# Grouped attention: value and output biases as one row added to x, keys projected with queries, and constants loaded in the setup

**Profile.** How to read it: one execution, slowest core, us unless ns; L and a number is a source line. 1 busy time by engine, 2 the same in 40 slices (tenths; PEclk the granted TensorE clock), 3 DMA queues, 4 the chain that set the end, 5 groups by cost and what they waited for, 6 DMA issues and landing times. The chain is left out here.

```text
span 1745.6 us, 33313 instructions
## 1 busy us (share of the span) xinstructions
PE 1584.3 (91%) x10768; PEld 1268.7 (73%) x10768; DVE 1103.5 (63%) x2458; ACT 844.4 (48%) x2326; POOL 736.9 (42%) x908
## 2 busy tenths in 40 slices
PE   4999969999999998999968988889999999878887
PEld 1556658888888886888845555479999999766776
DVE  3566647777777775555445565545556555589996
ACT  1344437777777776322224444445555555432221
POOL 3576715555455553232222222103333333357775
PEclk8999979999999999999979999989999999999998
DMA  5000020000000000000030000020000000000000
GB/s 220 1 0 0 0 85 3 4 2 3 3 2 3 3 2 21 1 1 1 1 121 1 0 0 0 1 88 8 8 7 7 6 4 2 1 3 13 9 12 13
DMA packets 15401, 28.74 MB, mean 16 GB/s; under 512 B 1489, under 2 KB 11986, under 8 KB 14546
## 3 DMA queue, kind: packets, MB, share of 16 engines
q1 hardware_dynamic: 15314, 27.63, 4.4%
HBM read 25.53 MB, written 2.10 MB: 16 GB/s over the span
## 5 line engine op out<-in xcount | busy, mean ns | idle before, releaser
L1272 POOL TENSOR_TENSOR weights_even<-weights_even,cross_reciprocal 128x512 f32<-128x512 f32 x64 | 67.0, 1047 | 256.5 <-DVE cross_reciprocal L1390 256.5
L845 POOL TENSOR_TENSOR weights_odd_early<-weights_odd_early,cross_reciprocal 128x512 f32<-128x512 f32 x64 | 66.6, 1040 | 199.0 <-DVE cross_reciprocal L976 199.0
L1317 ACT ACTIVATE weights_even<-bank,cross_shift 128x128 f32<-128x128 f32 x256 | 90.5, 366 | 102.0 <-DVE cross_shift L1382 102.0
L1039 PEld LDWEIGHTS bank<-ident,weights_odd_early 128*128 128x128 f32 x768 | 94.4, 142 | 44.8 <-issue 32.8
L1039 PE MATMUL bank<-ident,weights_odd_early 128*128 128x128 f32 x768 | 116.1, 274 | 1.7 <-DVE weights_odd_early L959 1.2
L2060 DVE TENSOR_REDUCE grouped_maxima<-bank 128x4 bf16<-128x512 f32 x128 | 82.3, 685 | 54.9 <-PE bank L2126 54.8
L885 ACT ACTIVATE weights_odd_early<-bank,cross_shift,cross_q_rms 128x128 f32<-128x128 f32 x256 | 113.5, 455 | 2.2 <-DVE cross_shift L953 2.2
L1974 ACT ACTIVATE grouped_probs<-bank 128x512 f32<-128x512 f32 x128 | 67.6, 600 | 84.9 <-PE bank L2144 84.9
L1611 POOL TENSOR_TENSOR mlp_low_inner<-mlp_inner,mlp_high_inner 128x512 fp32r<-128x512 f32 x36 | 48.4, 1345 | 125.9 <-ACT mlp_high_inner L1652 125.9
L1380 DVE TENSOR_REDUCE cross_maxima<-bank 128x4 f32<-128x512 f32 x64 | 44.2, 690 | 82.1 <-PE bank L1487 81.9
L367 POOL TENSOR_TENSOR causal_masked_maxima<-causal_maxima,causal_constants 128x512 bf16<-128x512 bf16 x64 | 67.7, 1079 | 63.2 <-DVE causal_maxima L492 63.1
(11 more groups left out here) (305 smaller groups left out, 5354.6 us busy)
## 6 DMA issues: line engine op xcount, KB each, us to landing
weights_odd_early<-in_weights SPq DMA_DIRECT2D x2, 3072.0 KB, 13.7
weights_even<-in_weights SPq DMA_DIRECT2D x2, 2560.0 KB, 11.9
weights_even<-in_weights SPq DMA_DIRECT2D x2, 1732.0 KB, 8.9
weights_odd_late<-in_weights SPq DMA_DIRECT2D x2, 1536.0 KB, 8.6
x<-in_x SPq DMA_DIRECT2D x4, 512.0 KB, 5.8
out<-mx_result SPq DMA_DIRECT2D x16, 128.0 KB, 1.7
weights_even<-in_weights SPq DMA_DIRECT2D x2, 512.0 KB, 8.7
cross_context<-in_context SPq DMA_DIRECT2D x16, 64.0 KB, 1.8
```

The costliest lines, as they stand in the source:

```text
L1039: last = pe.transpose(bank[:, j * P:(j + 1) * P], source, core.ident[:, :])
L1272: pool.tensor_tensor(probs[x], probs[x], reciprocal[x][:, :].unsqueeze(2).to_broadcast([P, JOBS, P]), ALU.mult).then_inc(probs_divided, 1)
L1317: last = act.activation(probs[x][:, j, :], bank_scores[x][:, j * P:(j + 1) * P], ACT.Exp, scale=SCALE, bias=shift[x][:, j:j + 1], accum_ou ...
```

**Starting point.**

- time before, median of 3 (lowest to highest): 1745.27 us (1742.03 to 1745.61)
- the profiled execution's own time: 1747.42 us
- its span: 1745.6 us
- PE busy over the span: 1584.3 us (91%)
- DVE busy: 1103.5 us (63%)
- ACT busy: 844.4 us (48%)
- POOL busy: 736.9 us (42%)
- PE busy, 1000 to 1028 us, inside the grouped attention: 24.79 of 28 us
- granted clock in that stretch: 1.00
- first to last start of the score matmuls (L2126): 888.2 to 1117.9 us

**Computes.**

```python
def _L1_attn_ref(x, Wq, bq, Wk, bk, Wv, bv, Wo, bo):
    D_MODEL, H, G = (256, 32, 8)
    D_K = D_MODEL // H
    GROUP_SIZE = H // G
    Bsz, Sln, _ = x.shape
    Q = (x @ Wq + bq).reshape(Bsz, Sln, H, D_K).transpose(0, 2, 1, 3)
    K = (x @ Wk + bk).reshape(Bsz, Sln, G, D_K).transpose(0, 2, 1, 3)
    V = (x @ Wv + bv).reshape(Bsz, Sln, G, D_K).transpose(0, 2, 1, 3)
    Qg = Q.reshape(Bsz, G, GROUP_SIZE, Sln, D_K)
    scores = jnp.einsum('bgmqd,bgkd->bgmqk', Qg, K) / jnp.sqrt(jnp.float32(D_K))
    attn = jax.nn.softmax(scores, axis=-1)
    out = jnp.einsum('bgmqk,bgkd->bgmqd', attn, V)
    out = out.reshape(Bsz, H, Sln, D_K).transpose(0, 2, 1, 3).reshape(Bsz, Sln, D_MODEL)
    return out @ Wo + bo
```

**Change tried.** The value bias and the output bias are no longer added on TensorE for every batch. At the layer's start, one row, `bv @ Wo + bo`, is made on all partitions and kept in SBUF, and Pool adds it to x of each batch after that batch has been normalised. The keys of batch t + 1 are projected together with its queries, early in step t; the values follow in a phase of their own. The step of every engine gets a new order, with waits that go with it. The constants of three layers (gains, the grouped attention's columns and row, the mask) are loaded at the end of the setup's transfers instead of at the start of each layer.

```diff
--- before.py
+++ after.py
...
@@ -200,6 +209,10 @@
                 if c == 0:
                     sp.dma_start(core.ident[:, :], ident_dram).then_inc(ident_loaded, 16)
             load_weights(sp, core, 0, weights[0])
+            sp.dma_start(core.gains[:, :], dram["gains"]).then_inc(core.constants_loaded, 16)
+            sp.dma_start(core.grouped_columns[:, :], dram["grouped_columns"]).then_inc(core.constants_loaded, 16)
+            sp.dma_start(core.grouped_row[:, :], dram["grouped_row"]).then_inc(core.constants_loaded, 16)
+            sp.dma_start(core.mask[:, :], dram["mask"]).then_inc(core.constants_loaded, 16)
 
         @block.gpsimd
         def _(pool):
...
@@ -801,7 +814,6 @@
         @block.sync
         def _(sp):
             layer.clear_last_layers_semaphores(sp)
-            sp.dma_start(gains[:, :], dram["gains"]).then_inc(small_loaded, 16)
 
             def load(b, s):
                 sp.wait_ge(out_filled, nonneg(GROUPS * (b - 1)))
...
@@ -1246,7 +1257,6 @@
         @block.sync
         def _(sp):
             layer.clear_last_layers_semaphores(sp)
-            sp.dma_start(mask[:, :], dram["mask"]).then_inc(small_loaded, 16)
 
             def load(p, s):
                 sp.wait_ge(layer.hT_filled, nonneg(BOTH * (p - 1)))
...
@@ -1879,11 +1889,12 @@
         wq, wk, wo = (region[:, k * EC * EMBED:(k + 1) * EC * EMBED].rearrange("p (c n) -> p c n", c=EC)
                       for k in range(3))
         wv = region[:, 3 * EC * EMBED:3 * EC * EMBED + EC * GROUPS * D].rearrange("p (c n) -> p c n", c=EC)
-        columns = sbuf("columns", [P, 2 * EC + PER])
+        columns = core.grouped_columns
         bias_q, bias_k = columns[:, 0:EC], columns[:, EC:2 * EC]
-        own = columns[:, 2 * EC:]
-        rows = sbuf("rows", [1, GROUPS * D + EMBED])
-        bias_v, bias_o = rows[:, 0:GROUPS * D], rows[:, GROUPS * D:GROUPS * D + EMBED]
+        own = columns[:, 2 * EC:2 * EC + PER]
+        bias_v = columns[:, 2 * EC + PER:]
+        bias = sbuf("bias", [P, EMBED])
+        wide_bias = sbuf("wide_bias", [P, EC, P])
         qT = sbuf("qT", [P, EC, P])
         qT_bf = [sbuf(f"qT_bf{s}", [P, EC, P], BF16) for s in range(2)]
         q_own = [sbuf(f"q_own{s}", [P, EC, PER, P]) for s in range(2)]
...
@@ -1927,8 +1940,6 @@
         @block.sync
         def _(sp):
             layer.clear_last_layers_semaphores(sp)
-            sp.dma_start(columns[:, :], dram["grouped_columns"]).then_inc(constants_loaded, 16)
-            sp.dma_start(rows[:, :], dram["grouped_rows"]).then_inc(constants_loaded, 16)
             load_weights(sp, core, n + 1, next_weights)
 
         @block.gpsimd
...
@@ -1957,13 +1968,19 @@
                                               own[:, m:m + 1].unsqueeze(2).to_broadcast([P, EC, P]), ALU.mult)
                 last.then_inc(k_bf_ready, 1)
 
+            def add_bias(b):
+
+                pool.wait_ge(bias_ready, 1)
+                pool.wait_ge(layer.h_ready, b + 1)
+                pool.tensor_tensor(core.batch_x(b), core.batch_x(b), bias[:, :], ALU.add).then_inc(bias_added, 1)
+
             def step(t, s):
                 if batch_there(t + 1):
                     narrow_q(t + 1, 1 - s)
+                    narrow_own_keys(t + 1, 1 - s)
+                    add_bias(t + 1)
                 if batch_there(t - 2):
                     layer.pool_rstd(pool, t - 2, STATISTICS_STEPS)
-                if batch_there(t + 2):
-                    narrow_own_keys(t + 2, s)
             batches(pool, step)
 
         @block.scalar
...
+                    last = act.activation(qT[:, c, :], bank_misc[:, EMBED + c * P:EMBED + (c + 1) * P], ACT.Identity,
                                           bias=bias_q[:, c:c + 1])
                 last.then_inc(q_ready, 1)
 
             def copy_values(b, s):
                 act.wait_ge(constants_ready, 2)
-                act.wait_ge(q_filled, b + 1)
+                act.wait_ge(v_filled, b + 1)
+                act.wait_ge(layer.y_filled, nonneg(b - 2))
                 act.wait_ge(out_filled, nonneg(GROUPS * (b - 1)))
                 act.activation(values_of(s, 0, D),
                                bank_misc[:, EMBED:EMBED + GROUPS * D].rearrange("p (i j d) -> p i j d", i=EC, d=D),
                                ACT.Copy).then_inc(v_ready, 1)
 
             def copy_keys(b, s):
-                act.wait_ge(constants_loaded, 2 * 16)
-                act.wait_ge(k_filled, b + 1)
+                act.wait_ge(core.constants_loaded, CONSTANTS)
+                act.wait_ge(q_filled, b + 1)
                 act.wait_ge(scoresT_filled, nonneg(GROUPS * (b - 1)))
                 act.wait_ge(k_bf_ready, nonneg(b - 1))
                 for c in range(EC):
@@ -2010,7 +2028,7 @@
 
             def copy_hT(b):
                 act.wait_ge(layer.hT_filled, b + 1)
-                act.wait_ge(q_filled, nonneg(b))
+                act.wait_ge(v_filled, nonneg(b))
                 act.activation(layer.hT[:, :, :], bank_misc[:, 0:EMBED].rearrange("p (c t) -> p c t", c=EC),
                                ACT.Copy).then_inc(layer.hT_ready, 1)
 
...
@@ -2020,30 +2038,38 @@
                 act.activation(headsT[:, :, :], bank_misc[:, EMBED:2 * EMBED].rearrange("p (c t) -> p c t", c=EC),
                                ACT.Copy).then_inc(headsT_ready, 1)
 
+            act.wait_ge(core.constants_loaded, CONSTANTS)
+            for c in range(EC):
+                last = act.activation(wide_bias[:, c, :], core.ones[:, :], ACT.Copy, scale=bias_v[:, c:c + 1])
+            last.then_inc(wide_ready, 1)
+            act.wait_ge(bias_filled, 1)
+            act.activation(bias[:, :], bank_misc[:, 0:EMBED], ACT.Copy).then_inc(bias_ready, 1)
+
             def step(t, s):
+                if batch_there(t + 1):
+                    copy_keys(t + 1, 1 - s)
+                    copy_queries(t + 1)
                 if batch_there(t):
-                    exponentials(t, 0, 0)
-                    exponentials(t, 0, 1)
+                    for j in range(SLOTS):
+                        exponentials(t, 0, j)
+                if batch_there(t - 1):
+                    copy_outT(t - 1)
                 if batch_there(t + 1):
-                    copy_queries(t + 1)
                     copy_values(t + 1, 1 - s)
                 if batch_there(t):
-                    exponentials(t, 0, 2)
-                    exponentials(t, 0, 3)
-                if batch_there(t - 1):
-                    copy_outT(t - 1)
-                if batch_there(t):
-                    for j in range(SLOTS):
-                        exponentials(t, 1, j)
+                    exponentials(t, 1, 0)
+                    exponentials(t, 1, 1)
+                if batch_there(t + 2):
+                    if batch_there(t - 1):
+                        act.wait_ge(headsT_filled, t)
+                    copy_hT(t + 2)
                 if batch_there(t - 1):
                     if batch_there(t + 2):
                         act.wait_ge(layer.hT_filled, t + 3)
                     copy_headsT(t - 1)
-                if batch_there(t + 2):
-                    if batch_there(t - 1):
-                        act.wait_ge(headsT_filled, t)
-                    copy_hT(t + 2)
-                    copy_keys(t + 2, s)
+                if batch_there(t):
+                    exponentials(t, 1, 2)
+                    exponentials(t, 1, 3)
             batches(act, step)
 
         @block.vector
...
@@ -2082,6 +2108,9 @@
 
             def update_x(b):
                 dve.wait_ge(layer.y_filled, b + 1)
+                dve.wait_ge(bias_added, b + 1)
+                if batch_there(b + 3):
+                    dve.wait_ge(v_ready, b + 4)
                 dve.tensor_tensor(layer.new_x[:, :], core.batch_x(b), bank_misc[:, 0:EMBED], ALU.add)\
                    .then_inc(layer.x_updated, 1)
 
@@ -2093,11 +2122,12 @@
             def step(t, s):
                 if batch_there(t):
                     row_maxima(t, s, 1, 0)
-                    row_maxima(t, s, 1, 1)
+                if batch_there(t + 2):
+                    layer.dve_normalise(dve, t + 2)
                 if batch_there(t + 1):
                     own_queries(t + 1, 1 - s)
-                if batch_there(t + 2):
-                    layer.dve_normalise(dve, t + 2)
+                if batch_there(t):
+                    row_maxima(t, s, 1, 1)
                 if batch_there(t - 2):
                     update_x(t - 2)
                 if batch_there(t - 1):
...
@@ -2112,7 +2142,14 @@
         @block.tensor
         def _(pe):
             pe.wait_ge(core.weights_loaded[n], 16 * WEIGHT_PARTS)
-            pe.wait_ge(constants_loaded, 2 * 16)
+            pe.wait_ge(core.constants_loaded, CONSTANTS)
+            pe.wait_ge(wide_ready, 1)
+            pe.matmul(bank_misc[:, 0:EMBED], core.ones[0:1, :], core.grouped_row[:, :], start=True, stop=False)
+            for c in range(EC):
```

(102 more changed lines are left out.)

**Predicted.** TensorE was taken to set the grouped stage's pace; 31 us saved over 15 batches, 3 us at the stage's start and 1 us at the cross attentions sum to 35 us: 1745 - 35 = 1710 us, between 1699 and 1727.

**Outcome.** Run time went down by 2.2%.

| | before | after |
|---|---|---|
| time, median (lowest to highest) | 1745.24 us (1742.03 to 1745.61) | 1706.60 us (1706.17 to 1706.94) |
| ratio, 95% interval | | 0.9776 [0.9763, 0.9789] |
| span of the profiled execution | 1745.6 us | 1704.7 us |
| start of the first h of the grouped attention | 877.2 us | 873.4 us |
| first score of the stage | 888.2 us | 887.4 us |

The kernel is 38.6 us faster. In the profiled executions the span fell by 40.9 us. Of that, 3.8 us come ahead of the grouped attention (877.2 to 873.4 us), and 37.7 us between its first h and its last transposed heads (252.8 us before, 215.1 us after); 0.6 us are lost behind it. Inside the stage the two ends differ: from first to last score the stage is 40.3 us shorter (229.7 to 189.4), while from the first h to the first score it is 3.0 us longer (11.0 to 14.0).

A forecast was written before the change was run, and what follows sets the result against it.

The forecast's parts named there:

- The work and the waits on TensorE's path: Grouped stage, per batch: two bias matmuls (0.36 and 0.59 us) and two waits (0.55 and 1.09 us) go, 2.59 us.
- The allowance of 0.5 us a batch for new waits: Grouped stage: 0.5 us a batch kept back for the later x update and lesser waits, leaving 2.1 us saved.
- The start of the stage: Grouped stage's start: 6.8 us wait goes, bias row costs about 2.5 us, longer pipeline filling about 1.5: 3 us saved.
- The cross attentions: Two cross attentions: earlier loads of their constants may give 1 us.
- The strongest way to the other side: Grouped stage: copies, products and narrowing in one chain delay scores 3 us a batch; kernel takes 1752 us; slower 0.03.

**Why the prediction was right, and where it was off.**

**The cause.** The kernel got 38.6 us faster because TensorE's queue sets the pace of the grouped attention (in the middle of the stage it was busy 88% of the time before and 98% after), and the change took both work and waits out of it: a batch went from 14.79 to 12.02 us, and from first to last score the stage went from 229.7 to 189.4 us. The larger part is the order. With the constants moved and the order changed, but the biases left as matmuls, the kernel took 1717.3 us, against 1742.2 with the constants moved alone: 25.0 us. The bias row took another 10.7 us in the new order (to 1706.6), and 10.7 us in the old one (1742.2 to 1731.5). Which part of the new order does it, keys with queries or the new places of the copies and of the values, no run tells apart. The constants took 3.0 us by the medians, with an interval that reaches no difference; the profiles show 1.9 us of it as a shorter wait.

**The work and the waits on TensorE's path: right in size, but one wait had the wrong name.** The prediction took 0.95 us a batch for the two bias matmuls, 0.55 us for a wait on the copied queries and 1.09 us for a wait on the transposed h. With the order alone both waits were gone and a batch took 13.11 us; with the bias row alone both stood as they were and a batch took 14.16 us. The wait of 0.55 us was not for the queries, though. The timeline of the kernel before shows it:

```profile
1018.03 0.62 ACT L1983 ACTIVATE grouped_qT<-bank,grouped_columns 128x128 f32<-128x128 f32 x2 [1.18 <-PE bank L2172]
...
1019.00 0.22 ACT L1991 ACTIVATE grouped_values<-bank 128x64 f32<-128x64 f32 x1 [0.35 <-PE bank L2155]
...
1019.29 0.29 PEld L2204 LDWEIGHTS bank<-grouped_rows,ones 1*128 1x128 f32 x2 [1.43 <-ACT grouped_qT L1983]
```

The code waits there for two copies. That of the queries ended by 1018.66 us, 0.63 us before TensorE went on; that of the values, which itself had waited for TensorE to weigh the values of an earlier batch, ended at 1019.22, 0.07 us before. In the new order the projection of the heads doesn't wait for the copied values, which are copied after it, and that is why this wait went.

**What work is worth when it leaves the path.** The two matmuls' 0.95 us were not worth the same everywhere. In the old order a batch gained 0.63 us (14.79 to 14.16), since a wait of 0.32 us for the copied output came out from behind the bias. In the new order it gained 1.09 us (13.11 to 12.02). Over 15 batches, less the 3.0 and 3.9 us that making the row cost at the start (see below), that would make some 6 and 12 us. The medians give 10.7 us for both, but each of these two differences is uncertain by some 4 to 5 us, an estimate from the intervals of the ratios, so their agreement shows nothing.

**The allowance of 0.5 us a batch for new waits: mis-sized.** The prediction had 2.1 us saved a batch over 15 batches, 31 us. A batch became 2.77 us shorter, and 40.3 us were measured from first to last score, 2.6 us for each of 15.5 batches. Hardly any new wait came: in the middle of the stage TensorE was idle for 3.6 of 175 us. The x update did wait, in seven batches for the copied values (3.3 us in all) and in five for Pool's addition to x (2.6 us), but the scores behind it were issued with next to no delay: 1.04 us behind the start of the group of matmuls ahead, against 0.98 us in the other place of that order. And the 16 matmuls that project keys and queries in one run took 1.89 us where two runs of eight had taken 1.09 us each, which the sum did not have.

**The start of the stage: failed.** The step was that the wait of 6.8 us for the row of biases goes, that making the row costs 2.5 us and the longer filling 1.5 us, so that 3 us are saved. Instead the stretch from the first h to the first score grew by 3.0 us (11.0 to 14.0). Moving the constants was worth 1.2 us of it (11.0 to 9.8): with that alone, TensorE still waited 5.54 us there, now for h, as the name behind a wait is only what came last, and the next one stood 1.2 us behind it. Making the row cost 3.0 us in the old order (9.8 to 12.8) and 3.9 in the new one (10.1 to 14.0). It puts 3.9 us in front of the transposed h (4.48 us from h's start in the changed kernel, 0.59 without the row), since its six matmuls took 3.2 us at a granted clock of 0.50, the lower of the two levels. The filling with keys and queries together cost 0.3 us without the row (9.8 to 10.1) and 1.2 us with it (12.8 to 14.0).

**The cross attentions: mis-sized.** The prediction had 1 us for the earlier loads of the two. The wait ahead of the first one's matmuls fell from 4.84 to 2.94 us, 1.9 us; at the second one the traces show no gain.

**The strongest way to the other side did not come about.** It was that the copies, products and narrowing in one chain would hold up the next scores by 3 us a batch. In the changed kernel Pool's narrowing ends at 997.61 us and the scores start at 998.35, so 0.7 us are to spare. The chain is near, though: with the narrowing put behind VectorE's products, the scores waited 0.40 us for it and the stage took 4.4 us more.

In the sum, 6 us too much hope at the start (3 saved forecast, 3 lost) and 9 us too much caution inside the stage partly cancelled: 1710 was forecast, 1706.6 measured. That the two numbers lie so close is partly luck.

**What to carry to other kernels.**

Where one engine's queue is the path and is 88% busy, read the waits inside one period as well as the work: here 1.64 us of waits a batch, taken out by the order of one shared PSUM bank's users, were worth more than 0.95 us of matmuls. Work that leaves the path can uncover a wait behind it, as 0.32 us of the 0.95 did in the old order. A wait is not worth its length: look at what would end second, as the first matmul of a layer that waited 6.8 us for a load waited 5.5 us for its input when the load was gone. When a matmul waits for several semaphores, compare the ends of all of them with its start: here the copy that the profile named had ended 0.63 us earlier. And what is computed once at a layer's start stands ahead of everything else: the row of biases, made behind an idle stretch of 5.76 us at a granted clock of 0.50, cost 3.9 us there, about a quarter of the 16 us that 1.09 us a batch makes over 15 batches.

**What the runs showed of the hardware.**

VectorE's products and Pool's narrowing slow each other, and VectorE pays the more. The same VectorE operation (128x256 in fp32, from SBUF to SBUF, times a column) took 349 ns on average with no Pool work beside it, 445 ns with one narrowing of the queries beside it (before), 564 ns with that and the addition to x, and 639 ns with all of Pool's narrowing. Pool's narrowing of the keys took 647 ns instead of 612, and that of the queries 711 instead of 612. The groups by line, of the kernel before, the bias row in the old order, the changed kernel (Pool) and the one with Pool's narrowing later (Pool):

```profile
L2069 DVE TENSOR_SCALAR grouped_q_own<-grouped_qT,grouped_columns 128x256 f32<-128x256 f32 x64 | 24.7, 445 | 32.4 <-ACT grouped_qT L1983 28.0 <-issue 4.5
...
L2092 DVE TENSOR_SCALAR grouped_q_own<-grouped_qT,grouped_columns 128x256 f32<-128x256 f32 x64 | 32.3, 564 | 25.5 <-ACT grouped_qT L1999 22.7 <-issue 2.8
...
L1959 POOL TENSOR_TENSOR grouped_qT_bf<-grouped_qT,ones 128x256 bf16<-128x256 f32 x16 | 11.4, 711 | 62.2 <-ACT grouped_qT L2000 52.3 <-issue 9.9
...
L1960 POOL TENSOR_TENSOR grouped_qT_bf<-grouped_qT,ones 128x256 bf16<-128x256 f32 x16 | 9.8, 612 | 78.8 <-DVE grouped_q_own L2096 78.8
```

Taken one by one in the changed kernel, the last three products took 0.70 us each and ended 0.15 us behind one of Pool's operations (995.33, 995.95 and 996.57 us, Pool's at 995.18, 995.81 and 996.42).

The Trainium skill, page "SBUF — State Buffer", section "Who interferes with whom", says that VectorE and GpSimd share one pair of ports, that `tensor_scalar` may take it, and that the one that comes second is blocked for the whole of the other's instruction. By that rule the trace agrees as far as the products wait in turn with Pool's operations (four take 2.21 us beside Pool, 1.14 us alone); which of them held the ports is not to be seen in these traces.

In the changed kernel this costs little, since VectorE is not on the path: its products end at 996.57 us, and in the whole stage TensorE's score matmuls were idle only 3.8 us for row maxima:

```profile
L2163 PE MATMUL bank<-grouped_kT_bf,grouped_qT_bf 32*128 32x512 bf16 x128 | 25.6, 395 | 6.0 <-DVE grouped_maxima L2086 3.8 <-issue 2.2
```
